# Self-attention scores of a Perceiver block: heads alternate between the two halves of the matmul array, one batch per group in four PSUM banks

## The chip, the cores and the metric

The kernel runs on one core of one Trainium2 chip. The metric is the device time of one execution in microseconds (us). Three runs of the kernel before gave 3231.7, 3231.82 and 3231.97 us.

## The reference

Three stages act on eight batches of 128 tokens with 512 channels: cross-attention to a context of 2048 tokens per batch, self-attention with a Sinkhorn normalisation, and a mixture of eight experts. Each has a layer norm ahead of it and a residual behind it. The change lies in the self-attention, which is:

```python
q, k, v = (proj(Wq, bq), proj(Wk, bk), proj(Wv, bv))        # 8 heads of 64 per batch
logits = jnp.einsum('bhqd,bhkd->bhqk', q, k) / jnp.sqrt(jnp.float32(D))
def body(_, la):
    la = la - logsumexp(la, axis=-1, keepdims=True)
    la = la - logsumexp(la, axis=-2, keepdims=True)
    return la
log_alpha = jax.lax.fori_loop(0, N_ITERS, body, logits)
attn = jnp.exp(log_alpha)
out = jnp.einsum('bhqk,bhkd->bhqd', attn, v)
```

One head of one batch thus needs a 128x128 matrix of logits, a product over 64 channels.

## The kernel before, in words

The kernel is a sequence of blocks. In each block every engine has its own queue, written out by hand in order, and the queues meet only through semaphores; between blocks stands a barrier of all engines. The change lies in one block of `self_attention` (lines 1000 to 1151), which makes queries, keys, values and logits and takes the first logsumexp over the rows. The sync queue and GpSimd have no work in it.

TensorE (PE) first turns the normalised tokens (`x_turn`, L1026). It then makes the projections in groups: `queries_keys(n)` for n of 0 to 15 (L1037; n below 8 is for batches 0 to 3, n of 8 and more for batches 4 to 7) and `values(b)` for b of 0 to 7 (L1050). Each group is 12 matmuls of 128 rows by 512 columns in type float32r into one of the two banks of `pw`. A group may begin when the group two before it has been read out of its bank (`qk_out`, `v_out`).

The logits come from `score(n)` (L1062), n of 0 to 15: four heads of batch n // 2, all even heads or all odd heads. The eight heads of a batch lie in `q_sb` and `k_sb` two to a column block: the even head in partitions 0 to 63 and the odd head in 64 to 127. A score group is therefore four float32 matmuls of 64 rows, all on the same half of the array's rows, into one of the two banks of `pL`. Each float32 matmul appears in the trace as two weight loads and two matmuls. A score group waits until the score group two before it has been read (`shifted`). PE's order is: queries and keys 8 to 15, each with one score group behind it; then values 0 to 7, each with one score group behind it. So 16 score groups follow 16 projection groups one for one.

ScalarE (ACT) copies queries and keys out of `pw` with their bias (L1087) and takes `exp` of the shifted logits (L1095), and at the end the logarithm of all sums (L1109). VectorE (DVE) has for each score group `first(n)`: a maximum from `pL` (L1118) and the subtraction of it into `AT` (L1119); then `sums(n - 1)`, the sum of the exponentials (L1123), which trails by one group; and from n = 8 on, ahead of `first(n)`, `values(n - 8)`, which adds the bias to the values in `pw` (L1138). After the block comes the barrier (L1155), then the block that turns and exponentiates the matrices (L1191 to L1269), the 19 Sinkhorn iterations (L1281 to L1350), the output projection and the routing, and the experts.

Of the kernel before, what the change touches and what calls it, by code (L numbers as in the profile page):

```python
# [4 lines left out]
F32 = mybir.dt.float32  # L5
# [3 lines left out]
ALU = mybir.AluOpType  # L9
ACT = mybir.ActivationFunctionType  # L10
AX = mybir.AxisListType

P = 128
B = 8
# [5 lines left out]
XH, DK = 16, 64  # L20
# [811 lines left out]
def self_attention(nc, x, x_bo, o_parts, row_scale, early, shared_space, bq, bk, bv, wo, bo, ident, x1, route, wg, b1, b2, buf,  # L832
# [11 lines left out]
    with es:  # L844
        sb = lambda n, s, d, e=es: e.enter_context(nc.sbuf_tensor(n, s, d))
        ps = lambda n, s, d, e=es: e.enter_context(nc.psum_tensor(n, s, d))
# [8 lines left out]
        def four(n):  # L855

            return bass.ds(4 * n, 4)

        def over(t, n):
            return t[:, four(n)].unsqueeze(2).to_broadcast([P, 4, P])  # L860
# [7 lines left out]
        with half:  # L868

            with ExitStack() as s1:  # L870
# [18 lines left out]
                @block.sync  # L889
                def _(sp):  # L890
                    def row(out, src, done):
                        sp.dma_start(out[:, :], src.rearrange("(a d) -> a d", a=1).to_broadcast([P, D])).then_inc(done, 16)
                    row(xbo, x_bo, xb_in)
                    for hf in range(2):
                        sp.dma_start(x1[:, 4 * hf:4 * hf + 4, :], x[4 * hf:4 * hf + 4].rearrange("b p d -> p b d")).then_inc(xs_in, 16)
                    sp.dma_start(early.rs[:, B - 1, :], row_scale[B - 1]).then_inc(early.rs_in, 16)
                    with nc.allow_non_contiguous_dma(reason="biases, once"):
                        sp.dma_start(bqk[:, 0, :], bq.rearrange("(t p) -> p t", p=P)).then_inc(c_in, 16)
                        sp.dma_start(bqk[:, 1, :], bk.rearrange("(t p) -> p t", p=P)).then_inc(c_in, 16)
                    row(bvb, bv, c_in)  # L900
                    for b in range(4, B):

                        sp.wait_ge(early.added, b - 1)
                        early.u_load(sp, o_parts, b)
                    sp.wait_ge(c_in, 48)
# [95 lines left out]
            with ExitStack() as s2:  # L1001
                lm = AT
                q_sb = sb("s_q", [P, DT, TOK], F32, s2)
                k_sb = sb("s_k", [P, DT, TOK], F32, s2)
# [3 lines left out]
                nm = sb("b_nm", [P, NM], F32, s2)  # L1008
                pt = ps("b_pt", [P, 2, DT, P], F32, s2)
                pw = ps("b_pw", [P, 2, 512], F32, s2)  # L1010
                pL = ps("b_pL", [P, 2, 4, P], F32, s2)
                normed, x_turned, x_hi, x_lo = (sem(n) for n in ("b_normed_x", "b_x_turned", "b_x_hi", "b_x_lo"))
                made, qk_out, v_out = sem("b_made"), sem("b_qk_out"), sem("b_v_out")
                logits, shifted, exped, summed = (sem(n) for n in ("b_logits", "b_shifted", "b_exped", "b_summed"))
# [4 lines left out]
                @block.tensor  # L1019
                def _(pe):  # L1020
                    def x_turn(t):
                        pe.wait_ge(normed, t + 1)
                        if t >= 2:
                            pe.wait_ge(x_lo, t - 1)
                        for c in range(DT):
                            last = nc.tensor.transpose(pt[:, t % 2, c, :], xn[:, t % 2, P * c:P * c + P], ident[:, :])  # L1026
                        last.then_inc(x_turned, 1)

                    def queries_keys(n):

                        hf, s, a = n // 8, n // 4 % 2, n % 4
                        pe.wait_ge(x_lo, 4 * hf + 4)
                        if n >= 2:
                            pe.wait_ge(qk_out, n - 1)
                        for t in range(DT):
                            for k, (w, c) in enumerate(((0, 0), (0, 1), (1, 0))):
                                last = nc.tensor.matmul(pw[:, n % 2, :], w_p[:, s, w, t, P * a:P * a + P],  # L1037
                                                        xT[:, c, t, 512 * hf:512 * hf + 512],
                                                        start=t + k == 0, stop=t == DT - 1 and k == 2)
                        last.then_inc(made, 1)  # L1040

                    def values(b):

                        if b >= 2:
                            pe.wait_ge(v_out, b - 1)
                        else:
                            pe.wait_ge(qk_out, 15 + b)
                        for t in range(DT):
                            for k, (c, w) in enumerate(((0, 0), (1, 0), (0, 1))):
                                last = nc.tensor.matmul(pw[:, b % 2, :], xT[:, c, t, P * b:P * b + P], w_p[:, 2, w, t, :],  # L1050
                                                        start=t + k == 0, stop=t == DT - 1 and k == 2)
                        last.then_inc(made, 1)

                    def score(n):
                        b = n // 2
                        pe.wait_ge(qk_out, 8 * (b // 4) + 8)
                        if n >= 2:
                            pe.wait_ge(shifted, n - 1)
                        for k in range(4):
                            h = 2 * k + n % 2  # L1060
                            r = slice(DK * (h % 2), DK * (h % 2) + DK)
                            last = nc.tensor.matmul(pL[:, n % 2, k, :], q_sb[r, h // 2, P * b:P * b + P],  # L1062
                                                    k_sb[r, h // 2, P * b:P * b + P], start=True, stop=True)
                        last.then_inc(logits, 1)

                    for t in range(4):
                        x_turn(t)
                    for n in range(8):
                        queries_keys(n)
                        if n < 4:  # L1070
                            x_turn(4 + n)
                    for n in range(8):
                        queries_keys(8 + n)
                        score(n)
                    for n in range(8):
                        values(n)
                        score(8 + n)
                @block.scalar
                def _(act):
                    def hi(t):  # L1080
# [30 lines left out]
                @block.vector  # L1111
                def _(dve):
                    step = chain(dve, step_done)

                    def first(n):

                        dve.wait_ge(logits, n + 1)
                        step(nc.vector.tensor_reduce(nm[:, four(n)], pL[:, n % 2, :, :], AX.X, ALU.max, negate=True))  # L1118
                        nc.vector.tensor_tensor(lm[:, four(n), :], pL[:, n % 2, :, :], over(nm, n), ALU.add).then_inc(shifted, 1)  # L1119

                    def sums(n):
                        dve.wait_ge(exped, n + 1)
                        nc.vector.tensor_reduce(s_[:, four(n)], ex[:, n % 2, :, :], AX.X, ALU.add).then_inc(summed, 1)  # L1123

                    def normalise(t):
                        if t >= 2:
                            dve.wait_ge(x_turned, t - 1)
                        nc.vector.tensor_scalar(xn[:, t % 2, :], x1[:, t, :], mv[:, t, 0:1], rstd[:, t:t + 1],
                                                ALU.subtract, ALU.mult).then_inc(normed, 1)

                    def lo(t):
                        dve.wait_ge(x_hi, t + 1)
                        nc.vector.tensor_tensor(xT[:, 1, :, P * t:P * t + P], pt[:, t % 2, :, :],
                                                xT[:, 0, :, P * t:P * t + P].bitcast(F32), ALU.subtract).then_inc(x_lo, 1)

                    def values(b):
                        dve.wait_ge(made, 16 + b + 1)
                        nc.vector.tensor_tensor(v_sb[:, b, :], pw[:, b % 2, :], bvb[:, :], ALU.add).then_inc(v_out, 1)  # L1138
                    normalise(0)
                    normalise(1)  # L1140
                    for t in range(B):
                        if t + 2 < B:
                            normalise(t + 2)
                        lo(t)
                    for n in range(NQ):
                        if n >= 8:
                            values(n - 8)
                        first(n)
                        if n:
                            sums(n - 1)  # L1150
                    sums(NQ - 1)


        nc.clear_and_free_semaphores(used)
# [200 lines left out]
        with ExitStack() as s6:  # L1355
# [18 lines left out]
            lm = sb("g_lm", [P, B, E], F32, s6)  # L1374
# [25 lines left out]
            shifted, exped, hot, counted = (sem(n) for n in ("g_shifted", "g_exped", "g_hot", "g_counted"))  # L1400
# [526 lines left out]
```

## Time and profile before

| what | us |
|---|---|
| median of three runs | 3231.82 |
| the profiled execution's own time | 3231.4 |
| its span, first to last instruction | 3229.5 |
| PE busy | 3064.3 |
| DVE busy | 1686.7 |
| ACT busy | 1444.4 |
| stretch of queries/keys 8 to 15 and score groups, from 2483.93 | 29.71 |
| stretch of values 0 to 7 and score groups, to 2546.35 | 32.71 |

The times in a profile are microseconds from the start of the span unless marked ns. PE is the matmul engine and PEld its weight loads, which overlap it; "L1062" is line 1062 of the kernel. In a table of stretches, the column PEclk is the granted TensorE clock as a share of its full speed of 2.4 GHz. In an extract in order of time, each row is a start, a duration from the first start to the last end, the engine, the line, the operation, what it writes and reads, the shape and the count; the brackets behind it give the idle time ahead of it and what ended that.

### The profile page before, as it was taken

To read this page: it belongs to the slowest core of one execution; us is meant where nothing else is said; L and a number is where in the kernel's file an instruction comes from. 1 tells how busy PE (TensorE), PEld (TensorE's weight loads), DVE (VectorE), ACT (ScalarE), POOL (GpSimd) and SP (SyncE) were. 2 spreads that over 40 slices of the span, in tenths; PEclk is the share of its full clock that TensorE was granted. 3 is DMA by queue.
4 is the path that set the end of the run, shared out by engine and by line. 5 is a ranking of instruction groups with operands and counts; after the bars stand their busy time and mean duration, and the time that the engine had idled before them with its cause. 6 is when DMAs were issued, how large, how long until landed. Compare 5 with 4: busy or idle time off the path is not lost. (4 is left out here: it accounts for less than half of the span.)

```text
span 3229.5 us, 61890 instructions
## 1 busy us (share of the span) xinstructions
PE 3064.3 (95%) x25870; PEld 2681.9 (83%) x25870; DVE 1686.7 (52%) x2791; ACT 1444.4 (45%) x2978; POOL 115.9 (4%) x88
## 2 busy tenths in 40 slices
PE   6899999999999999999999999999989789989997
PEld 5688888888888888888888888888746689979997
DVE  5355655665565556556556655655533765540001
ACT  3355555555555555555555555555532420012111
POOL 0000000000000000000000000000040320100001
PEclk9799999999999999999999999999989855589998
DMA  7311221121122112112111211211260000218661
GB/s 312 106 56 39 76 65 43 43 79 52 39 76 65 46 54 80 40 38 90 51 45 56 78 39 52 76 46 43 59 159 1 17 34 0 78 54 309 248 226 61
DMA packets 234635, 252.87 MB, mean 78 GB/s; under 512 B 22301, under 2 KB 169917, under 8 KB 233908
## 3 DMA queue, kind: packets, MB, share of 16 engines
q1 hardware_dynamic: 232852, 241.46, 23.5%
q0 software_dynamic: 1280, 4.20, 0.4%
q8 instruction: 153, 2.51, 0.3%
q10 hardware_dynamic: 288, 4.19, 0.3%
q14 instruction: 62, 0.51, 0.0%
HBM read 215.09 MB, written 34.70 MB: 77 GB/s over the span
## 5 line engine op out<-in xcount | busy, mean ns | idle before, releaser
L285 PE MATMUL fills<-wv_group,ctxT_hi 128*128 128x256 f32 x4096 | 776.4, 285 | 0.6 <-DVE ctxT_lo L503 0.6
L293 PE MATMUL fills<-ctxT_hi,wk_pairs 128*128 128x512 f32 x2048 | 702.6, 404 | 0.6 <-DVE keys L524 0.6
L285 PEld LDWEIGHTS fills<-wv_group,ctxT_hi 128*128 128x128 f32 x4096 | 644.0, 189 | 21.8 <-issue 18.2
L524 DVE SCALAR_TENSOR_TENSOR keys<-fills,bk,keys 64x512 fp32r<-64x512 f32 x512 | 383.9, 750 | 392.2 <-ACT keys L432 388.5
L285 PE MATMUL fills<-wv_group,ctxT_lo 128*128 128x256 f32 x2048 | 571.6, 279 | 0.0
L432 ACT ACTIVATE keys<-fills,bk 64x512 fp32r<-64x512 f32 x512 | 349.8, 683 | 399.3 <-PE fills L293 396.0
L293 PEld LDWEIGHTS fills<-ctxT_hi,wk_pairs 128*128 128x128 f32 x2048 | 384.9, 188 | 100.7 <-issue 23.8
L293 PE MATMUL fills<-ctxT_lo,wk_pairs 128*128 128x512 f32 x1024 | 400.4, 391 | 0.0
L517 DVE TENSOR_TENSOR values<-fills,values 128x512 fp32r<-128x512 f32 x256 | 176.7, 690 | 401.9 <-ACT values L427 401.9
L285 PEld LDWEIGHTS fills<-wv_group,ctxT_lo 128*128 128x128 f32 x2048 | 386.5, 189 | 0.0
L561 DVE TENSOR_TENSOR probsT<-probsT_ps,probsT 128x512 fp32r<-128x512 f32 x504 | 348.5, 692 | 68.9 <-ACT probsT L464 59.9
L350 PE MATMUL o_ps<-probsT,values 128*128 128x256 f32 x2048 | 347.9, 292 | 25.2 <-DVE probsT L561 19.5
L350 PEld LDWEIGHTS o_ps<-probsT,values 128*128 128x128 f32 x2048 | 286.5, 191 | 90.1 <-DVE probsT L561 81.9
L441 ACT ACTIVATE probs<-scores,neg_max 128x512 f32<-128x512 f32 x512 | 348.8, 690 | 13.5 <-DVE neg_max L532 11.1
L427 ACT CAST values<-fills 128x512 fp32r<-128x512 f32 x256 | 150.3, 587 | 454.4 <-PE fills L285 454.4
L464 ACT CAST probsT<-probsT_ps 128x512 fp32r<-128x512 f32 x504 | 295.5, 586 | 100.4 <-PE probsT_ps L337 94.5
L337 PE MATMUL probsT_ps<-ident,probs 128*128 128x128 f32 x2016 | 303.5, 273 | 3.8 <-DVE keys L524 3.0
L532 DVE TENSOR_REDUCE neg_max<-scores 128x1 f32<-128x2048 f32 x128 | 292.4, 2285 | 14.3 <-PE scores L326 14.2
L337 PEld LDWEIGHTS probsT_ps<-ident,probs 128*128 128x128 f32 x2016 | 234.0, 141 | 4.7 <-DVE keys L524 3.4
L293 PEld LDWEIGHTS fills<-ctxT_lo,wk_pairs 128*128 128x128 f32 x1024 | 193.2, 189 | 33.2
L1812 ACT ACTIVATE f_h<-f_ph,e_b1T 128x161 f32<-128x161 f32 x128 | 50.6, 395 | 224.0 <-PE f_ph L1772 223.9
L322 PE MATMUL scores<-keys,q 128*128 128x512 f32 x512 | 150.2, 415 | 0.0
(219 smaller groups left out, 3017.7 us busy)
## 6 DMA issues: line engine op xcount, KB each, us to landing
e_w<-in_L_ffn_W SPq DMA_DIRECT2D x64, 1024.0 KB, 8.8
ctx_stage<-in_ctx SPq DMA_DIRECT2D x128, 256.0 KB, 3.0
wv_group<-wv_split SPq DMA_DIRECT2D x64, 512.0 KB, 4.5
wk_pairs<-wk_split SPq DMA_DIRECT2D x128, 256.0 KB, 3.3
q<-q_split SPq DMA_DIRECT2D x256, 64.0 KB, 2.7
q_split<-p_qb SPq DMA_DIRECT2D x16, 512.0 KB, 3.9
o_parts<-o_half SPq DMA_DIRECT2D x128, 64.0 KB, 1.6
a_ua<-o_parts SPq DMA_DIRECT2D x32, 256.0 KB, 5.3
```

The costliest lines, as they stand in the source:

```text
L285: last = nc.tensor.matmul(pJ[:, bank[0], 256 * k:256 * k + 256], c[:, t, s:s + P], wv[:, w, t, :], start=t + n == 0, stop=t == DT - 1 and ...
L293: last = nc.tensor.matmul(pJ[:, bank[0], :], wk[:, p, w, t, :], c[:, t, 512 * j:512 * j + 512], start=t + n == 0, stop=t == DT - 1 and n == 2)
L337: last = nc.tensor.transpose(turned_bank(alone, j)[:, k, :], probs[:, P * (4 * j + k):P * (4 * j + k) + P], ident[:, :])
L350: last = nc.tensor.matmul(pO[:, 0:2 * P], values[:, g % 2, s, i, :], probsT[:, j % 2, k, :, :].rearrange("p n t -> p (n t)"), start=s == 0 ...
L427: nc.scalar.copy(values[:, g % 2, n:n + 2, :, 0:DK], pJ[:, bk_, :].rearrange("p (s h k) -> p s h k", s=2, h=4)).then_inc(fill_hi, 1)
L432: last = nc.scalar.activation(keys[hi_rows(j), x, 512 * j:512 * j + 512], pJ[DK * a:DK * a + DK, bk_, :], ACT.Identity, bias=bk_sb[hi_rows ...
L441: nc.scalar.activation(probs[:, 512 * c:512 * c + 512], pS[:, 512 * c:512 * c + 512], ACT.Exp, bias=neg_max[:, h % 2:h % 2 + 1], accum_out ...
L464: nc.scalar.copy(probsT[:, j % 2, :, 0, :], turned_bank(not more, j)).then_inc(pt_hi, 1)
L517: nc.vector.tensor_tensor(values[:, g % 2, n:n + 2, :, DK:2 * DK], pJ[:, bk_, :].rearrange("p (s h k) -> p s h k", s=2, h=4), values[:, g ...
L524: last = nc.vector.scalar_tensor_tensor(out=keys[lo_rows(j), x, 512 * j:512 * j + 512], in0=pJ[DK * a:DK * a + DK, bk_, :], scalar=bk_sb[h ...
L532: nc.vector.tensor_reduce(neg_max[:, h % 2:h % 2 + 1], pS[:, :], AX.X, ALU.max, negate=True).then_inc(maxed, 1)
L561: nc.vector.tensor_tensor(probsT[:, j % 2, :, 1, :], turned_bank(not more, j), probsT[:, j % 2, :, 0, :].bitcast(F32), ALU.subtract).then_ ...
```

## The change

`pL` becomes four banks in place of two, two for each batch. The score groups become eight groups of one batch each: `scores(b)` issues its eight heads in the order 0, 1, 2, ..., 7, so that even and odd heads alternate between partitions 0 to 63 and 64 to 127, and puts even heads in one bank and odd heads in another. One semaphore step of two releases both banks. A group waits until both banks of batch b - 2 have been read. PE's order becomes: queries and keys 8 and 9, scores(0), and so on to 14 and 15, scores(3); then values 0, scores(4), to values 3, scores(7); then values 4 to 7 with nothing between. On DVE, values 0 to 3 go ahead of `first(8)`, `first(10)`, `first(12)` and `first(14)`, values 4 goes ahead of the last `sums`, and values 5 to 7 go behind it. The number of matmuls, and the work of DVE and ACT, stay what they were.

```diff
-                pL = ps("b_pL", [P, 2, 4, P], F32, s2)
+                pL = ps("b_pL", [P, 4, 4, P], F32, s2)
...
-                    def score(n):
-                        b = n // 2
+                    def scores(b):
                         pe.wait_ge(qk_out, 8 * (b // 4) + 8)
-                        if n >= 2:
-                            pe.wait_ge(shifted, n - 1)
+                        if b >= 2:
+                            pe.wait_ge(shifted, 2 * b - 2)
                         for k in range(4):
-                            h = 2 * k + n % 2
-                            r = slice(DK * (h % 2), DK * (h % 2) + DK)
-                            last = nc.tensor.matmul(pL[:, n % 2, k, :], q_sb[r, h // 2, P * b:P * b + P],
-                                                    k_sb[r, h // 2, P * b:P * b + P], start=True, stop=True)
-                        last.then_inc(logits, 1)
+                            for u in range(2):
+                                r = slice(DK * u, DK * u + DK)
+                                last = nc.tensor.matmul(pL[:, 2 * (b % 2) + u, k, :], q_sb[r, k, P * b:P * b + P],
+                                                        k_sb[r, k, P * b:P * b + P], start=True, stop=True)
+                        last.then_inc(logits, 2)
...
                     for n in range(8):
                         queries_keys(8 + n)
-                        score(n)
+                        if n % 2:
+                            scores(n // 2)
                     for n in range(8):
                         values(n)
-                        score(8 + n)
+                        if n < 4:
+                            scores(4 + n)
...
-                        step(nc.vector.tensor_reduce(nm[:, four(n)], pL[:, n % 2, :, :], AX.X, ALU.max, negate=True))
-                        nc.vector.tensor_tensor(lm[:, four(n), :], pL[:, n % 2, :, :], over(nm, n), ALU.add).then_inc(shifted, 1)
+                        step(nc.vector.tensor_reduce(nm[:, four(n)], pL[:, n % 4, :, :], AX.X, ALU.max, negate=True))
+                        nc.vector.tensor_tensor(lm[:, four(n), :], pL[:, n % 4, :, :], over(nm, n), ALU.add).then_inc(shifted, 1)
...
                     for n in range(NQ):
-                        if n >= 8:
-                            values(n - 8)
+                        if n >= 8 and n % 2 == 0:
+                            values(n // 2 - 4)
                         first(n)
                         if n:
                             sums(n - 1)
+                    values(4)
                     sums(NQ - 1)
+                    for b in range(5, B):
+                        values(b)
```

## Rows read from the trace of the kernel before

**Rows 1.** The table of stretches: us, busy time (x instructions), granted clock, DMA.

```profile
core 0: us, PE busy (x) PEld busy (x) DVE busy (x) ACT busy (x) POOL busy (x), PEclk, DMA share, GB/s
2483.93:2513.64 29.71, 29.71 (x149) 22.97 (x148) 13.33 (x20) 10.30 (x16) 0.00 (x0) 1.00 0.00 1
2513.64:2546.35 32.71, 32.71 (x161) 25.11 (x160) 21.33 (x32) 5.29 (x9) 0.00 (x0) 1.00 0.00 1
...
169.60:2343.80 2174.20, 2146.32 (x14363) 1865.21 (x14364) 1294.53 (x1856) 1217.36 (x2483) 4.74 (x2) 1.00 0.19 56
```

**Rows 2.** The waits in the values' stretch: who waited for whom, total, times, longest.

```profile
ACT b_ex L1095 <- DVE s_AT L1119: 25.5, 8, 3.5
DVE s_v L1138 <- PE b_pw L1050: 7.9, 8, 1.0
DVE b_nm L1118 <- PE b_pL L1062: 4.8, 8, 2.1
```

**Rows 3.** PE in order of time, projection groups and score groups.

```profile
2469.70 14.30 PE L1037 MATMUL b_pw<-b_xT,s_wp 128*128 128x512 f32 x60
...
2516.64 1.16 PE L1062 MATMUL b_pL<-s_k,s_q 64*128 64x128 f32 x8
2517.72 3.06 PE L1050 MATMUL b_pw<-s_wp,b_xT 128*128 128x512 f32 x12
2520.71 1.16 PE L1062 MATMUL b_pL<-s_k,s_q 64*128 64x128 f32 x8
...
2524.80 1.16 PE L1062 MATMUL b_pL<-s_k,s_q 64*128 64x128 f32 x8
```

**Rows 4.** The same eight score matmuls, cut after one, two and four.

```profile
2516.64 0.37 PE L1062 MATMUL b_pL<-s_k,s_q 64*128 64x128 f32 x1
2516.64 0.48 PE L1062 MATMUL b_pL<-s_k,s_q 64*128 64x128 f32 x2
2516.64 0.71 PE L1062 MATMUL b_pL<-s_k,s_q 64*128 64x128 f32 x4
```

**Rows 5.** PE in the cross-attention: full-height scores, then half-height ones.

```profile
1007.68 1.17 PE L322 MATMUL scores<-keys,q 128*128 128x512 f32 x4
1008.78 0.73 PE L326 MATMUL scores<-keys,q 64*128 64x512 f32 x4
...
1008.78 0.50 PE L326 MATMUL scores<-keys,q 64*128 64x512 f32 x2
```

**Rows 6.** DVE in order of time, one of eight rounds of the values' stretch.

```profile
2516.74 0.69 DVE L1138 TENSOR_TENSOR s_v<-b_pw,s_bv 128x512 f32<-128x512 f32 x1 [0.99 <-PE b_pw L1050]
2517.83 0.69 DVE L1118 TENSOR_REDUCE b_nm<-b_pL 128x4 f32<-128x512 f32 x1 [0.40 <-PE b_pL L1062]
2518.56 0.69 DVE L1119 TENSOR_TENSOR s_AT<-b_pL,b_nm 128x512 f32<-128x512 f32 x1
2519.16 0.68 DVE L1123 TENSOR_REDUCE s_rowsum<-b_ex 128x4 f32<-128x512 f32 x1
```

**Rows 7.** The end of the block and the start of the next, PE, DVE and ACT.

```profile
2545.19 1.16 PE L1062 MATMUL b_pL<-s_k,s_q 64*128 64x128 f32 x8
2552.70 2.02 PE L1215 MATMUL c_pLT<-ident,c_la 128*128 128x128 f32 x8 [6.35 <-DVE c_ident L1268]
...
2546.39 0.69 DVE L1118 TENSOR_REDUCE b_nm<-b_pL 128x4 f32<-128x512 f32 x1 [0.39 <-PE b_pL L1062]
2547.11 0.69 DVE L1119 TENSOR_TENSOR s_AT<-b_pL,b_nm 128x512 f32<-128x512 f32 x1
2547.72 1.46 DVE L1123 TENSOR_REDUCE s_rowsum<-b_ex 128x4 f32<-128x512 f32 x2
...
2547.83 0.63 ACT L1095 ACTIVATE b_ex<-s_AT 128x512 f32<-128x512 f32 x1 [3.44 <-DVE s_AT L1119]
2548.48 1.28 ACT L1109 ACT_TABLE_LOAD   x1
2549.78 0.26 ACT L1109 ACTIVATE s_ls<-s_rowsum 128x64 f32<-128x64 f32 x1
2551.49 1.28 ACT L1237 ACT_TABLE_LOAD   x1 [1.46 <-PEq L1155]
```

**Rows 8.** PE near the block's start, where the granted clock was 0.50.

```profile
2449.70:2459.80 10.10, 7.85 (x23) 5.93 (x24) 4.04 (x7) 1.82 (x4) 0.00 (x0) 0.50 0.01 3
...
2454.09 5.49 PE L1037 MATMUL b_pw<-b_xT,s_wp 128*128 128x512 f32 x12 [1.40 <-DVE b_xT L1133]
```

## The prediction

> **What bounds the kernel now.** I read the table of stretches first. In the stretch with the queries, keys and eight score groups PE is busy for 29.71 of 29.71 us, and in the stretch with the values and the other eight for 32.71 of 32.71 us, both at the full granted clock, while DVE is busy for 13.33 and 21.33 us and ACT for less [rows 1]. The waits say the same from the other side: DVE and ACT wait for PE or for each other, and PE does not appear as one who waits [rows 2]. So PE's queue sets the end of both stretches. Behind PE's last matmul comes a tail that no PE work covers: maximum, shift, exponential, sum, a table load and the logarithm, which ends at 2550.04; the barrier then lets the next block begin at 2551.49 [rows 7]. No transfer runs here (1 GB/s), and everything after the barrier, the experts' weight loads too, is issued behind it. I take it that a block that ends earlier moves all of that by the same amount.
>
> **What a score group costs PE.** One round is a group of 12 projection matmuls and one score group. The rounds begin at 2516.64 and 2520.71, 4.07 us apart; a third start, 2524.80, is 4.09 later, so 4.08. Sixty projection matmuls with nothing between take 14.30 us [rows 3]. About 0.18 of it is the last one's end, which the next work overlaps (a matmul is drawn 0.40 long and they follow each other every 0.235), so twelve take 2.82. A score group costs 4.08 - 2.82 = 1.26 us. Inside it, two matmuls span 0.48 and eight span 1.16 [rows 3, 4], which is 0.68 / 6 = 0.113 us per matmul; eight are 0.90. The other 0.36 us is the entry and exit: the matmuls of 64 rows begin only when the last projection matmul is well through, and the reverse.
>
> **The change part by part.**
>
> *Half the entries and exits.* Sixteen groups become eight, of 16 matmul records each. If nothing overlapped, a new group would cost 0.36 + 16 x 0.113 = 2.17 us in place of 2 x 1.26 = 2.52: 0.35 saved, 2.8 over eight groups.
>
> *Alternating halves.* The trace of before has no float32 matmuls alternating, but a near relative: the cross-attention's half-height scores alternate halves and banks in float32r. Two of them, each drawn 0.50 us long, span 0.50 together, so they start at the same time; four of 512 columns span 0.73, where four of full height span 1.17 [rows 5]. Two halves thus do work side by side on this chip. The difference here is the order: a float32 head is two loads and two matmuls on its half before the next head comes, so the halves run A A B B A A B B. If matmuls start in order and each half takes one per 0.113 us, then A1 starts at 0, A2 and B1 at 1, B2 and A3 at 2: sixteen need nine steps, 1.02 us. The bounds are these. Lower: eight steps, 0.90. Upper: no overlap, 1.81 (and, as a rival below, a price on each change of half). I take nine steps, by the rows of the cross-attention as the nearest. A group then costs 0.36 + 1.02 = 1.38, eight of them 11.0 in place of 16 x 1.26 = 20.2: PE has **9.2 us** less.
>
> The Trainium skill, in "TensorE: Matmul & The Clock Gate", section "Part 3: Packing small matmuls — row/col tiling", has loads overlap matmuls in flight only on other rows of the array, and matmuls in strict order. The trace does not agree with the first: same-half matmuls that each need a new load follow every 0.113 us while each is drawn 0.27 long [rows 4]. By that rule the loads of A2 would be exposed and alternation would buy more than I count; by the row they are hidden already. The sum goes by the row.
>
> *The first stretch.* PE's four score groups go behind queries and keys 9, 11, 13 and 15. ACT's queue has queries_keys(10) behind exp(0), which waits for the first group's shift. What queues behind it: PE's group 12 needs that copy. The exponential is done about 0.05 + 0.73 + 0.69 + 0.63 = 2.1 us after the scores, less than the 2.82 of queries/keys 10; even with a table load of 1.28 (the row of the later one) the copy ends near 4.1, and PE wants it after two groups, 5.6. Nothing is lost: four groups give 4 x (2.52 - 1.38) = 4.6 us.
>
> *The values' stretch and the last four values.* Set 0 at the start of values 0. PE: a round of values and scores is 2.82 + 1.38 = 4.20, so scores 4 to 7 end at 4.2, 8.4, 12.6, 16.8, and values 4 to 7 at 19.6, 22.4, 25.3, 28.1. DVE, run without waits, takes from maximum to shift 0.73, from shift to sum 0.60 [rows 6], and I take 0.60 from sum to the next: 1.93 per score bank and 0.60 for a values read, 4.46 per batch. That is 0.26 more than PE's 4.20, so DVE slowly falls behind. It reads values 0 at 2.9, batch 4 from 4.2, values 1 at 8.0, values 2 at 12.5, values 3 at 16.9, the last maximum at 19.5, values 4 at 21.4 to 22.1, the last sum by 22.8. PE's waits: values 4 needs values 2 read (13.2, wanted at 16.8), values 5 needs values 3 (17.6, wanted at 19.6), values 6 needs values 4 (22.1, wanted at 22.4), values 7 needs values 5 (23.4, wanted at 25.3). Scores 6 need batch 4 shifted (7.5, wanted at 11.2), scores 7 batch 5 (12, wanted at 15.4). All hold, one with only 0.3 us to spare. PE ends at 28.1 in place of 32.7: 4.6 us, the rest of the 9.2.
>
> *The tail.* Now 2550.04 - 2546.35 = 3.69 us lie behind PE's end [rows 7]. After the change the sums are done at 22.8, table load and logarithm by 24.6, beside PE's values 6 and 7. What is late next is DVE's read of values 7: 0.1 after PE's end, as now [rows 6], and 0.69 long. The tail becomes 0.8: **2.9 us**.
>
> *The rest.* Two more PSUM banks (eight are then used: two each of `pt` and `pw`, four of `pL`) cost nothing in time. The sync queue and GpSimd have nothing in this block that could be passed.
>
> **Sum.** 9.2 + 2.9 = 12.1 us from the profiled execution's own time of 3231.4 (span 3229.5) gives 3219.3. The median of the runs is 0.4 higher: **3219.7 us**, 0.38% less. The likeliest case's own range is 3217 to 3222: one step fewer per group and the DVE slack kept on one side, a lag of DVE of up to 2 us on the other, and a shift of the clock's changes against the work behind the barrier, which I allow 1 us either way since three runs agree within 0.3.
>
> **Rivals.**
>
> *A. The halves don't overlap for two-pass float32.* The queue could hold B1's load back while A2 waits for its own, so that 16 matmuls keep 16 steps. Then only entries and the tail gain: 2.8 + 2.9 = 5.7, 3226.1 us. For it: the trace has no A A B B order. Against it: the pairs of the cross-attention start together although a load and a matmul of the first half stand ahead of the second half's load [rows 5]. Chance 0.16.
>
> *B. DVE becomes the bound of the values' stretch.* The Trainium skill warns of this in "TensorEngine Tiling (Array Packing)", section "Performance Considerations": splitting the array speeds up TensorE and leaves the reading of PSUM as it was. The rows here put DVE's 4.46 per batch against PE's 4.20, so the mechanism is present. If a batch costs DVE 5.0 (0.15 more for each of three to four semaphore waits), values 4 is read 4 x 0.54 = 2.2 us later, at 24.3, and PE waits about 1.9 at values 6. That gives 3221.6. Against it: back-to-back DVE starts of 0.60 [rows 6]. Chance 0.12.
>
> *C. Each change of half costs something, as an entry does: slower.* A new group has seven changes of half. At a full entry and exit, 0.36, that adds 2.5 us per group without overlap, 20 in all, against the 5.7 of case A: 3246 us. It decides from 5.7 / 56 = 0.10 us per change on. The four alternating matmuls with a span of 0.73 hold two or three changes and leave no room for it [rows 5]. Chance 0.03.
>
> *D. The granted clock falls in the block: slower.* At 0.50 twelve projection matmuls take 5.49 us in place of 3.06 [rows 8, 3], 2.4 more; five such groups eat the gain, all sixteen with the scores would give about 3265. Against it: the cross-attention, with half-height pairs in it, kept 1.00 for 2174 us [rows 1]. Chance 0.02.
>
> **How the numbers follow.** The forecast has 0.67, A 0.16, B 0.12, C and D 0.05 together. About 0.2% (6.5 us) is what a measurement of this kernel tells from no change, so faster means below 3225.4. The forecast and B lie there almost wholly; of A about a third does. Faster 0.67 + 0.12 + 0.05 = 0.84, less 0.01; same 0.12; slower 0.05. The range goes from 3217 up to 3226.5: it takes in A's point and leaves out the slow cases and the ends.
>
> **What would show it.** Right: eight score groups of 16 records that span about 1.3 us (nine steps of 0.113 and a matmul's 0.27), not 2.1; pairs of score matmuls that start together, of different heads; rounds of two projection groups and scores of 7.0 us in the first stretch and of 4.2 in the second; PE without idle time before values 6; the logarithm done before PE's last matmul; 0.8 us between PE's end and DVE's last read. Wrong: a span of 2.1 (A), PE waiting for `v_out` at values 6 or 7 by more than 0.5 us (B), steps above 0.113 at each change of half (C), a granted clock under 1.00 between the first score and the block's end (D), or blocks after the barrier whose lengths differ from before by more than 1 us.

## The result

The changed kernel took 3214.05 us by the median of six runs (3211.68 to 3218.28), the one before 3231.76 beside it (3225.15 to 3232.24). The ratio is 0.9954, with a 95% interval of 0.9944 to 0.9965: faster by 11 to 18 us. The forecast was 3219.7 us with a range of 3217 to 3226.5, so the sign holds, and the median lies 3 us below the range and below the likeliest case's own range, which begin at the same 3217. Later jobs repeated both kernels. Over all of them the mean is 3228.9 us for the one before (106 runs, 3222.9 to 3233.3) and 3214.0 for the changed one (16 runs, 3210.5 to 3218.8), 15.0 us apart with a standard error of 0.8; in the three jobs that timed both unaltered, the means were 15.6, 16.4 and 13.5 us apart (three executions far off, above 3700 us, are left out of all means here). The three runs shown before the prediction, 3231.7 to 3231.97, were from the upper part of that scatter.

The profiled execution of the changed kernel took 3218.28 us with a span of 3216.4. That is 13.1 us less than the profiled one of before, less than the 17.7 between the medians. Its table of stretches has the block in two parts, from the first scores to the values and from there to the first work behind the barrier; compare [rows 1]:

```profile
core 0: us, PE busy (x) PEld busy (x) DVE busy (x) ACT busy (x) POOL busy (x), PEclk, DMA share, GB/s
2486.93:2508.74 21.81, 21.81 (x137) 17.20 (x137) 10.98 (x17) 9.56 (x14) 0.00 (x0) 1.00 0.00 1
2508.74:2539.24 30.50, 28.09 (x162) 21.44 (x160) 24.47 (x39) 7.88 (x13) 0.00 (x0) 1.00 0.00 1
...
2447.80:2539.27 91.47, 85.99 (x448) 67.16 (x448) 44.90 (x72) 27.94 (x44) 0.01 (x1) 0.94 0.00 1
```

The last row is the whole block, from VectorE's first normalisation to its first work in the next block. The same stretch of the kernel before is

```profile
2447.79:2551.53 103.74, 95.52 (x448) 74.18 (x448) 46.77 (x73) 27.51 (x44) 0.02 (x1) 0.94 0.00 1
```

so the block gives 103.74 - 91.47 = 12.27 us, PE's busy time 9.5 of them. In order of time PE now reads, to be held against [rows 3, 4] (scores are line 1061 here); the last rows are the first, second and fourth cuts of one group:

```profile
2486.93 1.16 PE L1061 MATMUL b_pL<-s_k,s_q 64*128 64x128 f32 x16
2488.02 5.88 PE L1037 MATMUL b_pw<-b_xT,s_wp 128*128 128x512 f32 x24
2493.83 1.16 PE L1061 MATMUL b_pL<-s_k,s_q 64*128 64x128 f32 x16
...
2511.74 1.16 PE L1061 MATMUL b_pL<-s_k,s_q 64*128 64x128 f32 x16
2512.83 3.06 PE L1050 MATMUL b_pw<-s_wp,b_xT 128*128 128x512 f32 x12
2515.82 1.16 PE L1061 MATMUL b_pL<-s_k,s_q 64*128 64x128 f32 x16
...
2525.08 5.87 PE L1050 MATMUL b_pw<-s_wp,b_xT 128*128 128x512 f32 x24
2531.16 5.88 PE L1050 MATMUL b_pw<-s_wp,b_xT 128*128 128x512 f32 x24 [0.20 <-DVE s_v L1139]
...
2493.83 0.38 PE L1061 MATMUL b_pL<-s_k,s_q 64*128 64x128 f32 x2
2493.83 0.49 PE L1061 MATMUL b_pL<-s_k,s_q 64*128 64x128 f32 x4
2493.83 0.71 PE L1061 MATMUL b_pL<-s_k,s_q 64*128 64x128 f32 x8
```

Sixteen matmuls span what eight did, 1.16 us. Two span 0.38 where one spanned 0.37, four 0.49 where two did 0.48, eight 0.71 where four did: the records start in pairs from the very first. Near the end stands the only wait of PE in these stretches, 0.20 us at values 6. The end of the block, DVE and ACT, answers to [rows 7]:

```profile
2530.42 0.68 DVE L1139 TENSOR_TENSOR s_v<-b_pw,s_bv 128x512 f32<-128x512 f32 x1
2531.02 0.68 DVE L1124 TENSOR_REDUCE s_rowsum<-b_ex 128x4 f32<-128x512 f32 x1
2531.61 0.68 DVE L1139 TENSOR_TENSOR s_v<-b_pw,s_bv 128x512 f32<-128x512 f32 x1
2534.27 0.69 DVE L1139 TENSOR_TENSOR s_v<-b_pw,s_bv 128x512 f32<-128x512 f32 x1 [1.98 <-PE b_pw L1050]
2537.07 0.69 DVE L1139 TENSOR_TENSOR s_v<-b_pw,s_bv 128x512 f32<-128x512 f32 x1 [2.10 <-PE b_pw L1050]
2539.27 1.10 DVE L1272 CAST c_ident<-ident 128x128 bf16<-128x128 f32 x1 [1.51 <-PEq L1159]
...
2530.60 1.28 ACT L1110 ACT_TABLE_LOAD   x1
2531.89 0.26 ACT L1110 ACTIVATE s_ls<-s_rowsum 128x64 f32<-128x64 f32 x1
```

The logarithm ends at 2532.15, 4.9 us ahead of PE's end at 2537.04; DVE's last read ends at 2537.76, 0.72 after it.

### The profile page after: what moved, and what is told of

It reads as the page before. It is cut to its first block and busy times, and to the rows that moved or that the text cites. A ratio compares the mean times of both kernels' runs of the same rounds, so it can differ in the third digit from the quotient of the medians.

```text
span 3216.4 us, 61882 instructions
## 1 busy us (share of the span) xinstructions
PE 3054.5 (95%) x25870; PEld 2673.1 (83%) x25870; DVE 1684.6 (52%) x2791; ACT 1447.5 (45%) x2978; POOL 115.7 (4%) x88
```

## The experiments

Theory 1 was that the block holds the whole gain and that the rest is scatter. Theory 2 was that something outside the block became shorter too, because what stands behind it now begins at another place against the changes of the granted clock. Within the block the rivals were those of the prediction. All kernels were timed beside the one before. To compare blocks I give the stretch from the first normalisation to the first work behind the barrier (103.74 us before, 91.47 after). In six profiles with the changed kernel's block it took 90.7 to 91.5 us (mean 91.2), in seven with the block of before 102.4 to 104.3 (mean 103.5), so a single difference against before can be off by 1 us; the means are 12.3 apart.

**The changed kernel again.** No edit; this is the first of two repeats.

> The changed kernel once more, unaltered. Theory 1 (the whole gain lies in the block): the two profiled executions differ by 12.3 us from the block's first event to the barrier and by under 1 us elsewhere, so this run gives a gain of 12 to 13 us over the kernel before, ratio 0.9960 to 0.9963, and the larger medians seen (14.9 to 17.7 us) were scatter. Theory 2 (work behind the barrier also got shorter, since the changes of the granted clock fall elsewhere in it): a gain of 15 us or more again, and a profile in which the Sinkhorn set-up or the stages behind it are 2 us or more shorter than in the profile of before.

Median 3210.80 us (3210.62 to 3212.22, five runs) against 3227.41, ratio 0.9949 (0.9935 to 0.9963), again more than the block, and more than the 12 to 13 us that theory 1 gave for this run. Block 91.1 us. The profile shows where executions of one kernel differ: the stretch from the cross-attention's first transpose to the end of the loop took 2279.2 us here and 2284.3 in the first profile, and the stage behind the Sinkhorn iterations 96.5 and 99.7. The Sinkhorn set-up did not get shorter between the two. Theory 2 foresaw a gain above 15 us, and scatter in those two places can still be the reason: both theories survive.

**The halves not alternating.**

```diff
-                        for k in range(4):
-                            for u in range(2):
+                        for u in range(2):
+                            for k in range(4):
```

> The changed kernel with the eight heads of a batch in the order 0, 2, 4, 6, 1, 3, 5, 7, so that the halves no longer alternate; groups, banks and order stay. If pairing of the halves saved the time, a score group spans 16 x 0.112 + 0.27 = 2.05 us in place of 1.16, each of eight groups costs 0.89 more, and the gain over the kernel before falls by 7.1, less the 0.2 that PE waited at values 6, to 5 to 6 us. If the gain came from fewer entries and the tail alone, the time stays that of the changed kernel.

Block 95.2 us, 3.8 more than the changed kernel and not 6.9 (7.1 less 0.2), so a gain of 8.5 in place of the expected 5 to 6; median 3215.95 us, ratio 0.9964 (0.9950 to 0.9978). The pairing does save time, but the blocked order does not lose all of it:

```profile
2489.48 1.71 PE L1061 MATMUL b_pL<-s_k,s_q 64*128 64x128 f32 x16
2491.12 5.88 PE L1037 MATMUL b_pw<-b_xT,s_wp 128*128 128x512 f32 x24
...
2524.58 11.47 PE L1050 MATMUL b_pw<-s_wp,b_xT 128*128 128x512 f32 x48
```

A span of 1.71 is (1.71 - 0.27) / 0.112, or 13 steps, not 16. Record by record, the fifth even matmul of this group starts at 2490.026 and the first odd one at 2490.032, though three even ones stand between them in the program. So odd heads started ahead of the program's order. The cost is 8 x 0.55 = 4.4 us on PE, less 0.5: values 4 to 7, the last row, run in one piece in 11.47 us, where the changed kernel took 11.96 with its wait for DVE.

**Two and two heads.**

```diff
-                        for k in range(4):
-                            for u in range(2):
+                        for u, k in ((0, 0), (0, 1), (1, 0), (1, 1), (0, 2), (0, 3), (1, 2), (1, 3)):
```

> The changed kernel with the heads of a batch in the order 0, 2, 1, 3, 4, 6, 5, 7: four matmul records on one half, then four on the other. So far eight records per half took 8 steps of 0.112 us in the order two and two (span 1.16), and 13 steps in the order eight and eight (span 1.71), where the first odd record started with the fifth even one. Theory L (a half may run ahead of the program's order by about four records): here too nearly all pair up, eight to nine steps, span 1.16 to 1.3. Theory S (strict order, at most the next record alongside): four and four give 13 steps or more, span 1.7 or above.

```profile
2489.98 1.26 PE L1060 MATMUL b_pL<-s_k,s_q 64*128 64x128 f32 x16
2491.17 5.88 PE L1037 MATMUL b_pw<-b_xT,s_wp 128*128 128x512 f32 x24
```

A span of 1.26, nine steps, as theory L had it. The single run took 3212.22 us and the block 91.4, as long as the changed kernel's.

**The values spread as before.** Two groups of values ahead of each of scores 4 to 7, on PE and DVE alike:

```diff
                         values(n)
-                        if n < 4:
-                            scores(4 + n)
+                        if n % 2:
+                            scores(4 + n // 2)
...
                         if n >= 8 and n % 2 == 0:
-                            values(n // 2 - 4)
+                            values(n - 8)
+                            values(n - 7)
...
-                    values(4)
                     sums(NQ - 1)
-                    for b in range(5, B):
-                        values(b)
```

> The changed kernel with the values spread as before: two value groups ahead of each of scores 4 to 7, the last scores last. Only the tail comes back. PE's work is unchanged. Behind PE's end come two maxima, two shifts, exponential, sum, table load and logarithm, by the rows about 5.6 us against 0.8 now. Expected if the tail's price is as in the rows: block 4.6 to 4.8 us longer than the changed kernel's, gain over before 7.5 to 8 us. If DVE was the bound of the values' stretch in the changed kernel, the loss is under 3 us, since DVE then has time to spare.

Block 95.5 us, 4.05 more than the changed kernel; median 3219.66 us, ratio 0.9972 (0.9960 to 0.9983). The tail is as worked out, PE and ACT:

```profile
2534.80 1.16 PE L1061 MATMUL b_pL<-s_k,s_q 64*128 64x128 f32 x16
...
2541.32 0.26 ACT L1110 ACTIVATE s_ls<-s_rowsum 128x64 f32<-128x64 f32 x1
```

From 2535.96 to 2541.58 are 5.6 us in place of 0.7. The 0.6 to 0.8 missing from the expected loss is PE: from values 0 to its end it needs 27.6 us here and 28.3 in the changed kernel, though the work is the same. By the blocked order 0.5 of these 0.7 are what the changed kernel loses to DVE's pace; no run separates the other 0.2.

**Sixteen groups, new order of the values.** `scores(b)` is replaced by the old `score(n)` on four banks, with two of them behind each of values 0 to 3:

```diff
                         if n < 4:
-                            scores(4 + n)
+                            score(8 + 2 * n)
+                            score(9 + 2 * n)
```

> Sixteen score groups of four heads on one half, as before, without pairing; only the order of the values' stretch is the new one (value 0, two score groups, and so on, values 4 to 7 last). Expected: the tail's 2.9 us and four entries and exits of 0.36 us, a gain of 4.3 us over the kernel before. If the tail is hidden for free only with shorter scores, the gain is under 2 us.

```profile
2515.87 1.71 PE L1061 MATMUL b_pL<-s_k,s_q 64*128 64x128 f32 x16
2517.51 3.06 PE L1050 MATMUL b_pw<-s_wp,b_xT 128*128 128x512 f32 x12
2520.51 1.71 PE L1061 MATMUL b_pL<-s_k,s_q 64*128 64x128 f32 x16
```

Block 98.1 us, a gain of 5.6; median 3219.57, ratio 0.9975 (0.9966 to 0.9985). More than the 4.3, since two groups back to back overlap as in the blocked order: sixteen records again span 1.71. A round of values is 4.64 us, where before it took 2 x 4.08 - 2.82 = 5.34 for the same work; four times 0.70 and the tail's 2.9 are 5.7. The expectation had priced the joint entry alone.

**Delays behind the block.** From here on the question was the 2 to 3 us beyond the block. Two small casts were added to the kernel before, eleven to the changed one, in VectorE's chain ahead of the Sinkhorn iterations:

```diff
                     step(nc.vector.tensor_copy(c_p[:, :, 0], c32[:, :]))
+                    for _ in range(2):
+                        step(nc.vector.tensor_copy(c_p[:, :, 0], c32[:, :]))
```

> The kernel before with two more small casts (0.26 us each by the trace) in the chain of VectorE that opens the Sinkhorn block, so all that follows starts 0.5 us later. So far the excess over the block's 12.3 us is scatter seen in two places that the change doesn't touch: the cross-attention took 2279 or 2284 us, and the stage behind the Sinkhorn iterations 96.4 or 99.5 us, by profile, each with its own pattern of granted clock. Theory 1 (both are drawn anew in each execution, whatever the kernel): this kernel takes 0.5 us more than the one before, with the same scatter (3224 to 3233). Theory 2 (the later start shifts the odds of the short form behind the Sinkhorn): the same time or up to 2 us less in spite of the added work.

> The changed kernel with eleven such casts, 2.9 us. Theory 1: 2.9 us more than the changed kernel, so 3215.8 by the mean of its eleven runs (3212.9), a gain of about 12.4 us over the mean of before (3228.2). Theory 2: the changed kernel owed 2 to 3 us of its gain to the place of its later stages against the clock's changes and loses that here: 3217 to 3219, a gain of 9.5 to 11 us.

The kernel before with 0.5 us more work was 2.4 us faster by the mean of eleven runs (3227.3 against 3229.7 in the same job; standard error of the difference 0.75), ratio 0.9992 (0.9983 to 1.0001). The changed kernel took 3223.7 by the mean, ratio 0.9983. Its eleven casts cost 7.0 us and not 2.9, since one of them took 4.39 (below). That makes it 2.7 over the sum of mean and delay by all runs of the changed kernel, 0.4 by those of its job. So the first speaks for theory 2, though its ratio does not exclude 1, and the second doesn't decide.

**Both kernels again, in that job.** No edits.

> The kernel before against itself, for the scatter. Theory 1: ratio 1 within 0.1%, median between 3225 and 3232; its profile shows again one of the two lengths of the cross-attention (2279 or 2284 us) and one of the two behind the Sinkhorn iterations (96.4 or 99.5), independent of each other. Theory 2: where the cross-attention is short, the stage behind the Sinkhorn is long in this kernel.

> The changed kernel a third time, in the same job as the others. Theory 1: runs from 3210.5 to 3218.5 with a mean near 3213 to 3215, gain over the mean of the before runs of this job 12 to 14 us. Theory 2: mean under 3213 and a gain of 15 us or more. In the profile the block from the first score to the barrier is again 12.3 us shorter, and the last four value groups hold PE for under 0.5 us.

The kernel before against itself: ratio 1.0001 (0.9992 to 1.0010), median 3230.56. Its profile had the cross-attention at 2281.5 us and the stage behind the Sinkhorn at 96.3, against 2284.1 and 99.5 in the first: that a short cross-attention comes with a long stage there, as I had put it for theory 2, is wrong, and the cross-attention has more than two lengths. Its block took 102.4 us and not 103.7: the first 12 projection matmuls took 4.38 us at a granted clock of 0.66 (its mean from their start to the next turns), against 5.49 at 0.50 [rows 8]. The changed kernel: median 3217.12, ratio 0.9958 (0.9945 to 0.9972), mean 3216.2 and 13.5 below that of before. Block 91.3 us.

**Four casts in either.** The same edit with `range(4)`.

> The changed kernel with four more small casts ahead of the Sinkhorn iterations; the profile gives their price, 1.0 us or, if they cost what eleven did, 2.5. Theory 1 (the later stages' lengths are drawn independently of where they start): the mean of the runs lies that much above the mean of the changed kernel (3214.0 over 16 runs), within 1 us. Theory 2 (the start decides the odds): it deviates from that by 1.5 to 3 us, either way.

> The kernel before with the same four casts. Two casts had made it 2.4 us faster by the mean in spite of 0.5 us of work. Theory 1 (that was scatter): its mean lies above the mean of before in this job by the casts' price, within 1 us. Theory 2: it deviates by 1.5 to 3 us.

In both, the stretch ahead of the iterations grew by 5.2 to 5.4 us, again by one cast beside a pass of GpSimd. The changed kernel rose by 5.0 (mean 3219.0, ratio 0.9968), so it does not deviate, where theory 2 wanted 1.5 us or more. The one before rose by 2.0 (3231.7 against 3229.7, ratio 1.0006), 3.3 less than its delay.

**Delays ahead of the block, where nothing collides.** Four, eight and twelve reciprocals in the kernel before and six in the changed one:

```diff
+                    for _ in range(4):
+                        step(nc.vector.reciprocal(rstd[:, :], std[:, :]))
                     step(nc.vector.reciprocal(rstd[:, :], std[:, :]))
```

> The kernel before, delayed ahead of the self-attention's block: four more reciprocals of 128x8 numbers in VectorE's chain, 0.2 us each by the row of the one there, with nothing beside them (about 1 us with their hand-overs). The pads ahead of the Sinkhorn hit a GpSimd pass there (one cast took 4.39 us beside it), so these stand elsewhere. Theory 1 (placement doesn't matter): mean of before plus the measured delay, within 1 us. Theory 2 (the unpadded kernel before stands badly against the clock's changes): faster than that by 1.5 to 3 us.

> The same with eight reciprocals, about 2 us. Theory 1: mean of before plus the delay, within 1 us. Theory 2: below it by 1.5 to 3 us unless this place is as bad as the unpadded one.

> The same with twelve, about 3 us. Theory 1: mean of before plus the delay, within 1 us. Theory 2: the deviations of the three delays differ from each other by 1.5 us or more.

> The changed kernel with six reciprocals, about 1.5 us. Theory 1: mean of the changed kernel (3214.0) plus the delay, within 1 us. Theory 2: if the changed kernel owes 2 us of its gain to its place, this one loses some of it and lies 1 to 3 us above that.

The mean of before in this job is 3227.99 (28 runs, standard error 0.5). All delays of the kernel before, with the mean minus that of before in the same job:

```
delay us   mean - before   deviation from the delay (standard error)
0.5        -2.4            -2.9 (0.75)
0.95       -2.5            -3.4 (0.66)
1.9        -0.4            -2.3 (0.76)
2.85       +2.9             0.0 (1.1)
5.3        +2.0            -3.3 (0.95)
```

This is theory 2 as far as the kernel before goes: a delay of 0.95 us made it 2.5 us faster, and a delay three times as long cost its full price. Unpadded, it stands in one of the worse of the six places tried. Each delay is also a few instructions more, and no run adds instructions without delay, so that they act by the delay alone is not shown. The changed kernel with 1.4 us of delay took 3212.8 by the mean (five runs, ratio 0.9954, 0.9941 to 0.9967), 2.6 below mean and delay, with an error of 1.4; theory 2 had put it 1 to 3 above.

One place where executions differ is PE's last projections in the stage behind the Sinkhorn iterations. These are its rows in the kernel before: first undelayed, then delayed by 0.95, then undelayed again (the repeat in the later job):

```profile
2865.79 1.66 PE L1568 MATMUL g_pg<-g_wg,g_xT 128*128 128x8 f32 x8 [1.75 <-ACT g_xT L1622]
2867.30 5.47 PE L1553 MATMUL d_pY<-s_wop,d_oT 128*128 128x512 f32 x12
2872.57 0.75 PE L1562 MATMUL g_pX<-ident,g_xn 128*128 128x128 f32 x4
2873.08 3.00 PE L1553 MATMUL d_pY<-s_wop,d_oT 128*128 128x512 f32 x12
```

```profile
2861.29 1.06 PE L1570 MATMUL g_pg<-g_wg,g_xT 128*128 128x8 f32 x8 [1.75 <-ACT g_xT L1624]
2862.20 3.01 PE L1555 MATMUL d_pY<-s_wop,d_oT 128*128 128x512 f32 x12
2865.05 0.60 PE L1564 MATMUL g_pX<-ident,g_xn 128*128 128x128 f32 x4
2865.40 3.01 PE L1555 MATMUL d_pY<-s_wop,d_oT 128*128 128x512 f32 x12
```

```profile
2862.02 1.06 PE L1568 MATMUL g_pg<-g_wg,g_xT 128*128 128x8 f32 x8 [1.75 <-ACT g_xT L1622]
2862.93 3.01 PE L1553 MATMUL d_pY<-s_wop,d_oT 128*128 128x512 f32 x12
```

The same twelve matmuls took 5.47 us at a granted clock of 0.50 and 3.01 at 1.00, after the same wait of 1.75 us for ACT. That group and its neighbour (1.66 against 1.06) are the 3.0 us by which the stage is 99.5 or 96.6 us long. But the third extract has the short form without any delay, and the changed kernel has the long one (5.47) in two of three profiles. So this stage varies from one execution to the next in either kernel, and it is not shown to be what a delay, or the change, gains.

All profiles together put bounds on what lies outside the block. Behind it, from the first work behind the barrier to the end, five profiles with the block of before and nothing altered there took 676.3 us by the mean (674.8 to 678.0), and eight with the changed kernel's order or a variant of it 675.7 (673.9 to 677.6): 0.5 apart with an error of 0.9. Ahead of it, where no change reaches, four of the one and nine of the other are 0.7 apart with an error of 0.8, in the same direction.

## Why the prediction was right, and where it was wrong

*What bounds the kernel* was right: PE's queue up to its end and an uncovered tail behind it. PE's busy time in the block fell by 9.5 us, and the block by 12.27 (12.3 by the means of all profiles) against the 12.1 worked out.

*Entry and exit*, 0.36 us per group, stand: groups of twice the records entered and left as often as forecast, and a round of values and scores kept 4.08 us while it did twice the scores.

*Alternating halves*: the mechanism was right, the number of steps was not. Nine steps came from the assumption that matmuls start in program order, A A B B. The span of 1.16 has eight, the lower bound. The blocked order (13 steps for eight and eight) and the order of two and two heads (9 steps) show why: matmuls of the other half start up to some four records ahead of their place. The Trainium skill, in "TensorE: Matmul & The Clock Gate", section "Part 3: Packing small matmuls — row/col tiling", has them in strict order; here the start times of the blocked order say otherwise. The term was 0.9 us too small. The same section also lets a load run ahead of matmuls when it goes to the background weight buffer, whatever its rows; the prediction had left that out, and the steps of 0.113 on one half agree with it.

*DVE in the values' stretch*: the forecast left 0.3 us to spare at values 6. The trace has a wait of 0.20, and the blocked order says that PE lost 0.5 there in all. Rival B's mechanism was present at a quarter of its price of 1.9. With 0.2 us lost at the block's start, where the long run of projections begins at 2469.90 and not at 2469.70 [rows 3], it makes up for most of the 0.9 gained above. That the block came out within 0.2 of the forecast is in part luck. The Trainium skill's warning in "TensorEngine Tiling (Array Packing)", section "Performance Considerations", that reading PSUM may become the next limit, agrees with that wait: DVE's rounds take 4.43 us (reads of values at 2512.70, 2517.13, 2521.56, 2525.99) against PE's 4.08.

*The tail*: 2.9 forecast; it went from 3.69 to 0.72, which is 2.97. The spread order brought it back at the 5.6 worked out.

*No overlap* (A), *a price on each change of half* (C) and *a lower clock in the block* (D) are refuted by the span of 1.16 and by PEclk 1.00 over both stretches.

*What failed* are two steps outside the block. The first is the base: the 3231.8 of three runs was taken for the kernel's time, where over 106 runs it is 3228.9, between 3222.9 and 3233.3. The second is that a block which ends earlier moves all behind it by the same amount, with 1 us either way for a shift of the clock's changes against that work, "since three runs agree within 0.3". Delays alone moved the mean of the kernel before by up to 3.4 us against their price, so that term should have been some 3 us. Of the 5.7 us between the forecast and the median, 2.9 are the base, 0.2 the block, and some 2.7 the second step. The next block also begins with less idle time of PE behind it, 3.41 us against 6.35 [rows 7], and at a granted clock of 1.00 where the kernel before had 0.50; its first four turns span 0.65 us, and the eight of before 2.02:

```profile
2540.44 0.65 PE L1219 MATMUL c_pLT<-ident,c_la 128*128 128x128 f32 x4 [3.41 <-DVE c_ident L1272]
```

That stretch up to the iterations took 56.3 us in three profiles of the changed kernel and 56.5 to 56.7 in two of before, 0.3 of the gain.

So of 15.0 us between the means, 12.3 are shown in the block and about 0.3 behind it. The remaining 2.4 have an error of at least 0.8: the mean of before itself lay between 3227.5 and 3230.0 us from job to job. They are as large as the deviations that delays of 0.5 to 1.9 us give the kernel before. That the changed kernel's earlier block end moved it to a better place is argued from this and not shown: its own delays gave 2.6 below, 0.1 below and 2.7 (or 0.4) above, each with an error of 1 to 1.5, and the profiles show no stage that is shorter by as much. Scatter is the rival: the cross-attention, which no change here touches, varies by 6 us between executions. The cause of the 2.4 stays open.

## What to carry to other kernels

Products over 64 channels that stand in both halves of the partitions paired up here when consecutive ones alternated halves and banks, and also when they alternated in fours of records; in blocks of eight records they paired only at the seam. Work that nothing in the block waits for, such as the values' projections, belongs behind the work that has a long chain after it on other engines (4.05 us here). Before a change of a few us is forecast or judged, time the kernel before many times and once with a delay of 1 us: if the delayed one is faster, as it was here by 2.5 us, a single comparison can't tell a few us from nothing.

## What the runs showed of the hardware

Float32 matmuls of 64 rows, two records each, ran in pairs on the two halves at one step of 0.112 us per pair, the weight loads included. In the blocked order a matmul record of the idle half started 6 ns after one that stands four places ahead of it in the program.

A cast of 128x64 from float32 to bfloat16 on VectorE, 0.22 us elsewhere, took 4.39 beside a subtraction of 4.50 us on GpSimd; the rows are of the changed kernel with four extra casts:

```profile
2594.93 4.50 POOL L1321 TENSOR_TENSOR s_wop<-s_wo,s_wop 128x2048 fp32r<-128x2048 f32 x1 [1.47 <-ACT s_wop L1315]
...
2595.11 4.39 DVE L1350 CAST c_cp<-c_left 128x64 bf16<-128x64 f32 x1
```

The cast ended 0.07 us after the subtraction. Without the extra casts that chain is through by the time the subtraction starts. Four casts of 1.0 us together thus cost 5.2 there, which is why the later delays stand elsewhere.
